# Queries made in the attention's last steps, pooling from normalised rows, and a reordered prologue with x loaded in nine pieces

## The diff under test

- x is loaded in nine pieces: group 0, groups 1 to 3, groups 4 to 7, and then six pieces of four groups from within the loop on the queue, each behind four context loads. VectorE waits for the next piece once in four steps, and not for all of x in step 3. The loads of `a_wq` and `a_wk` come last in the prologue.
- The queries are counted in half chunks (k = 0 to 15). Half chunks 0 to 2 are made in the last three steps of the attention and copied by ScalarE over rows of xn2T that are no longer needed; 3 to 5 are copied in the same way in `middle`, two of them made ahead of the state, and chunks 0 to 2 are then scaled in SBUF in one instruction each.
- Chunks 0 to 6 are pooled from the normalised rows with a constant mask, one iteration later than before; only chunk 7 is pooled from x with weights and a shift.
- VectorE reads the offsets of a tile for `combine` in two parts, the first ahead of the wait for the tile's last matmul, and not piece by piece.

```diff
+NCH = 8
+EARLY = 3
+MADE = 6
+
+
+def half_of(t, k):
+
+    return t[:, :].rearrange("p (j i d) -> p j i d", i=NCH, d=D)[:, 2 * (k % 2):2 * (k % 2) + 2, k // 2, :]
+
+
+def group_of(k, g):
+
+    return (2 * (k % 2) + g) * NCH + k // 2
...
+            pool.memset(m.pool_mask[:, :], 0.0).then_inc(m.masked, 1)
+            pool.wait_ge(m.masked, 1)
+            pool.tensor_copy(m.pool_mask[:, 0:(NCH - 1) * (T + GB)].rearrange("p (i n) -> p i n", n=T + GB)[:, :, 0:GB],
+                             m.batch_mask[:, :].unsqueeze(1).to_broadcast([P, NCH - 1, GB])).then_inc(m.masked, 1)
...
-            sp.dma_start(x_all[:, 0:XC * D].rearrange("p (g d) -> p g d", d=D), x_v[:, 0:XC, :]).then_inc(x_first, 16)
+
+            def load_x(g0, n, landed):
+                sp.dma_start(x_all[:, ds(g0 * D, n * D)].rearrange("p (g d) -> p g d", d=D),
+                             x_v[:, ds(g0, n), :]).then_inc(landed, 16)
+
             def load(g, r):
 
                 wait_for(sp, pv_ready, g - (NR - 1))
@@ -261,19 +285,24 @@
                 sp.dma_start(last_rows[r][:, :],
                              last_v[ds(g * GB, GB), :].unsqueeze(1).to_broadcast([GB, T, D])).then_inc(ctx_in[r], 16)
 
+            load_x(0, 1, x_first)
+            sp.dma_start(last_all[:, :], last_v).then_inc(last_in, 16)
             load(0, 0)
-            sp.dma_start(last_all[:, :], last_v).then_inc(last_in, 16)
-            for t, v in ((a_wv, w["a_wv"]), (m.a_wq, w["a_wq"]), (m.a_wk, w["a_wk"])):
-                sp.dma_start(t[:, :, :], by_chunk(v)).then_inc(w_in, 16)
-            for g in range(1, NR):
+            load_x(1, XC - 1, x_second)
+            load(1, 1)
+            sp.dma_start(a_wv[:, :, :], by_chunk(w["a_wv"])).then_inc(w_in, 16)
+            for g in range(2, NR):
                 load(g, g)
+            load_x(XC, XC, x_rest)
             m.load_router(sp)
-            for j in range(1, X_CHUNKS):
-                sp.dma_start(x_all[:, j * XC * D:(j + 1) * XC * D].rearrange("p (g d) -> p g d", d=D),
-                             x_v[:, j * XC:(j + 1) * XC, :]).then_inc(x_rest, 16)
-            with sp.Fori(1, NG // NR) as k:
+            for t, v in ((m.a_wq, w["a_wq"]), (m.a_wk, w["a_wk"])):
+                sp.dma_start(t[:, :, :], by_chunk(v)).then_inc(aq_in, 16)
+            with sp.Fori(1, NG // NR - 1) as k:
                 for r in range(NR):
                     load(k * NR + r, r)
+                load_x(k * NR + NR, XC, x_rest)
+            for g in range(NG - NR, NG):
+                load(g, g % NR)
...
-                    pe.wait_ge(last_in, 16)
-                    for dc in range(DC):
-                        last = turn(pe, psP[:, dc * P:(dc + 1) * P], last_all[:, dc * P:(dc + 1) * P], ident[:, :])
-                    last.then_inc(last_turned, 1)
-                    pe.wait_ge(w_in, 16 * W_LOADS)
+                    pe.wait_ge(w_in, 16)
...
+            def early(k, g):
+
+                wait_for(pe, early_copied, k - 1)
+                if k == 0 and g == 0:
+                    pe.wait_ge(aq_in, 32)
+                for dc in range(DC):
+                    last = pe.matmul(psC[k % 2][:, g * D:(g + 1) * D], xn2T[:, group_of(k, g) * DC + dc, :],
+                                     m.a_wq[:, dc, :], start=(dc == 0), stop=(dc == DC - 1))
+                if g == 1:
+                    last.then_inc(early_done, 1)
+
             def step(i, r, ahead, front, mid, back, last_one):
                 f, c, b, a = i, i - 1, i - 2, i - 3
                 even, odd = r % 2, (r + 1) % 2
                 rc = (r + NR - 1) % NR
+                drain = i - NG if isinstance(i, int) else -1
...
+                if drain == 1:
+                    early(1, 0)
...
+                    if isinstance(f, int) and f == 0:
+                        pe.wait_ge(last_in, 16)
+                        for dc in range(DC):
+                            last = turn(pe, psP[:, dc * P:(dc + 1) * P], last_all[:, dc * P:(dc + 1) * P], ident[:, :])
+                        last.then_inc(last_turned, 1)
...
+                if drain == 1:
+                    early(1, 1)
+                if drain == 2:
+                    early(2, 0)
+                    early(2, 1)
...
+                if drain == 0:
+                    early(0, 0)
+                    early(0, 1)
...
+                if isinstance(i, int) and i >= NG:
+                    k = i - NG
+                    act.wait_ge(early_done, k + 1)
+                    copy(half_of(m.xn2T, k), psC[k % 2].rearrange("p (g d) -> p g d", g=2)).then_inc(early_copied, 1)
...
+                if isinstance(i, int) and i == 0:
+                    dve.wait_ge(x_second, 16)
                 if isinstance(i, int) and i == NR - 1:
-                    dve.wait_ge(x_rest, 16 * (X_CHUNKS - 1))
                     dve.wait_ge(w_product_copied, 2)
                 if back:
...
+                    if r == NR - 1 and not (isinstance(i, int) and i < 0):
+                        wait_for(dve, x_rest, (i - r) * (16 // NR) + 16)
...
-        def queries(i):
-
-            for h in range(2):
-                wait_for(pe, q_scaled, 2 * i + h - 1)
-                for g in range(2):
-                    at = ((2 * h + g) * NCH + i) * DC
-                    for dc in range(DC):
-                        last = pe.matmul(psR[h][:, g * D:(g + 1) * D], xn2T[:, at + dc, :], m.a_wq[:, dc, :],
-                                         start=(dc == 0), stop=(dc == DC - 1))
-                last.then_inc(r_done, 1)
-
-        queries(0)
+        def queries(k):
+
+            if k - 2 < MADE:
+                wait_for(pe, r_copied, k - 1 - EARLY)
+            else:
+                pe.wait_ge(q_scaled, k - 1)
+            for g in range(2):
+                at = group_of(k, g) * DC
+                for dc in range(DC):
+                    last = pe.matmul(psR[k % 2][:, g * D:(g + 1) * D], xn2T[:, at + dc, :], m.a_wq[:, dc, :],
+                                     start=(dc == 0), stop=(dc == DC - 1))
+            last.then_inc(r_done, 1)
+
+        for k in range(EARLY, MADE - 1):
+            queries(k)
...
         def pool_rows(i):
-            pe.wait_ge(weights_done, i + 1)
+
+            pe.wait_ge(xn_done, C * i + C)
+            if i == 0:
+                pe.wait_ge(m.masked, 2)
+            for j in range(C):
+                pe.matmul(psPool[j * T:(j + 1) * T, :], m.pool_mask[:, i * T:(i + 1) * T], q_c[:, j, i, :],
+                          start=(i == 0), stop=False)
+
+        def pool_last_rows():
+
+            i = NCH - 1
+            pe.wait_ge(weights_done, 1)
             for src, dst, n, ready in ((bn2_c, psShift, 1, shift_done), (x_c, psPool, D, pool_done)):
                 for j in range(C):
-                    last = pe.matmul(dst[j * T:(j + 1) * T, :], pool_c[:, j, i, :], src[:, j, i, 0:n],
-                                     start=(i == 0), stop=(i == NCH - 1))
-                if i == NCH - 1:
-                    last.then_inc(ready, 1)
+                    last = pe.matmul(dst[j * T:(j + 1) * T, :], pool_last[:, j, :], src[:, j, i, 0:n],
+                                     start=(n == 1), stop=True)
+                last.then_inc(ready, 1)
...
-        queries(1)
-        queries(2)
-        for i in range(NCH):
-            if i + 3 < NCH:
-                queries(i + 3)
-            pool_rows(i)
-            if 1 <= i < NCH - 1:
+        for k in range(MADE - 1, MADE + 2):
+            queries(k)
+        for i in range(NCH - 1):
+            if 2 * i + MADE >= MADE + 2 and i + MADE // 2 < NCH:
+                queries(2 * i + MADE)
+                queries(2 * i + MADE + 1)
+            if i >= 1:
+                pool_rows(i - 1)
                 for h in range(2):
                     turn_rows(i - 1, h)
+        pool_rows(NCH - 2)
+        pool_last_rows()
...
+        for k in range(EARLY, MADE):
+            act.wait_ge(r_done, k - EARLY + 1)
+            act.activation(half_of(q_all, k), psR[k % 2].rearrange("p (g d) -> p g d", g=2), ACT.Copy).then_inc(r_copied, 1)
...
         def scale_q(i):
-            s = s_rows[:, :].rearrange("p (q t) -> p t q", q=QS).unsqueeze(1).to_broadcast([P, 2, T, QS])
+            s = lambda n: s_rows[:, :].rearrange("p (q t) -> p t q", q=QS).unsqueeze(1).to_broadcast([P, n, T, QS])
+            if 2 * i < MADE:
+                wait_for(dve, r_copied, 2 * i + 2 - EARLY)
+                q = q_c[:, :, i, :].rearrange("p g (t q) -> p g t q", q=QS)
+                dve.tensor_tensor(q, q, s(C), ALU.mult).then_inc(q_scaled, 2)
+                return
             for h in range(2):
-                dve.wait_ge(r_done, 2 * i + h + 1)
+                dve.wait_ge(r_done, 2 * i + h + 1 - EARLY)
                 dve.tensor_tensor(q_c[:, 2 * h:2 * h + 2, i, :].rearrange("p g (t q) -> p g t q", q=QS),
-                                  psR[h][:, :].rearrange("p (g t q) -> p g t q", g=2, q=QS), s, ALU.mult) \
```

(66 more changed lines are left out.)

## What the kernel has to compute

```python
# x: (128, 32, 256), ctx: (128, 257, 256), all float32
n = layernorm(x)                                   # 1: cross attention
k, v = split(ctx @ Wkv)
x = x + softmax((n @ Wq) k^T / 16) @ v
n = layernorm(x)                                   # 2: retention
Q, K, V = n @ Wq2, n @ Wk2, n @ Wv2
m = einsum('btd,bt->td', K, V.sum(-1))
S[t] = 0.96875 * S[t-1] + m[t]                     # a scan over t, S[0] = S[1]
x = x + reshaped(S) * Q
n = layernorm(x)                                   # 3: 8 experts, 3 per batch
pooled = n.mean(axis=1)
w = top3(softmax(tanh(pooled @ W1 + b1) @ W2 + b2))
x = n + sum_e w[e] * gelu(n @ Wa[e]) @ Wb[e]       # added to x, which is kept as read
```

## Where the time went without the edit

| what | before |
|---|---|
| median of 3 runs | 945.73 us |
| the profiled execution's own time | 946.02 us |
| its span in the trace | 944.3 us |
| TensorE matmul busy | 874.8 us (93%) |
| VectorE busy | 588.6 us (62%) |
| ScalarE busy | 530.4 us (56%) |
| GpSimd busy | 213.8 us (23%) |
| mean granted TensorE clock | 0.969 of full |

### Profiler output for the unedited kernel

One profiled execution on the slowest core, in us unless ns is written; L12 is line 12 of the kernel. 1 busy time (PEld: TensorE's weight loads), 2 busy tenths in 40 slices (PEclk: granted clock), 3 DMA queues, 4 the chain that ended last, 5 costly groups with the idle time before them and its releaser, 6 DMA issues.

```text
span 944.3 us, 20238 instructions
## 1 busy us (share of the span) xinstructions
PE 874.8 (93%) x5820; PEld 734.0 (78%) x5820; DVE 588.6 (62%) x1458; ACT 530.4 (56%) x1040; POOL 213.8 (23%) x627
## 2 busy tenths in 40 slices
PE   6799999999667569999999999999999999999995
PEld 4577777777456358888888888888888888899995
DVE  2477777777463565666565656555566676688755
ACT  4365656565113676565665556464666666677750
POOL 3123232322143123212110211222122221033300
PEclk9899999999888879999999999999999999999997
DMA  9855555552031067243434242432223323455574
GB/s 291 264 179 173 180 170 178 172 180 72 1 112 40 28 212 235 90 163 107 136 111 156 91 157 91 133 119 85 90 90 92 110 90 102 140 177 169 176 290 179
DMA packets 90922, 132.83 MB, mean 141 GB/s; under 512 B 3922, under 2 KB 54226, under 8 KB 90322
## 3 DMA queue, kind: packets, MB, share of 16 engines
q1 hardware_dynamic: 90834, 131.81, 42.7%
HBM read 123.41 MB, written 8.39 MB: 140 GB/s over the span
## 4 chain that ended last, share of the span: by engine, by line
PE 66%; DVE 3%; issue 2%; ACT 1%; DVEq 1%; DMA 1%; SPq 0%; ACTq 0%
PE pair L1313 27%; PE pair L1286 27%; PE pair L736 3%; PE pair L1320 3%; PE pair L1295 3%; PE pair L84 2%; DVE bn L876 1%; DMA own_b<-in_L_ffn_Wb_dram 1%; DVEq L1084 1%; DVE xn2T L865 1%; DVE x_rows L1377 1%; PE pair L751 0%; ACT xn2T L818 0%; DVE acc L1214 0%; ACT xnT L824 0%
## 5 line engine op out<-in xcount | busy, mean ns | idle before, releaser
L1249 DVE TENSOR_TENSOR h_lo<-pair,h_hi 128x512 fp32r<-128x512 f32 (+1 forms) x224 | 134.3, 602 | 126.2 <-ACT pair L1182 125.8
L1181 ACT ACTIVATE h_hi<-pair 128x512 fp32r<-128x512 f32 (+1 forms) x224 | 118.4, 528 | 166.6 <-PE pair L1286 166.4
L1092 POOL COPY cols<-xnT 128x64 f32 x368 | 109.9, 351 | 442.7 <-issue 442.7
L1313 PE MATMUL pair<-h_hi,wb_hi 128*128 128x512 f32 (+1 forms) x448 | 161.4, 360 | 2.0 <-DVE h_lo L1249 1.8
L1286 PE MATMUL pair<-x_hi,wa_hi 128*128 128x512 f32 (+1 forms) x448 | 160.2, 358 | 0.0
L1286 PE MATMUL pair<-x_lo,wa_hi 128*128 128x512 f32 (+1 forms) x448 | 159.1, 355 | 0.0
L1313 PE MATMUL pair<-h_lo,wb_hi 128*128 128x512 f32 (+1 forms) x448 | 159.0, 355 | 0.0
L1313 PE MATMUL pair<-h_hi,wb_lo 128*128 128x512 f32 (+1 forms) x448 | 159.0, 355 | 0.0
L1286 PE MATMUL pair<-x_hi,wa_lo 128*128 128x512 f32 (+1 forms) x448 | 159.0, 355 | 0.0
L1214 DVE SCALAR_TENSOR_TENSOR acc<-pair,slot_w,acc 128x64 f32 x408 | 91.7, 277 | 82.4 <-issue 39.6
L1182 ACT ACTIVATE pair<-pair 128x512 f32<-128x512 f32 (+1 forms) x224 | 117.7, 525 | 0.0
(11 more groups left out here) (202 smaller groups left out, 1238.5 us busy)
## 6 DMA issues: line engine op xcount, KB each, us to landing
acc<-in_ctx_dram SPq DMA_DIRECT2D x32, 1024.0 KB
raw_a<-in_L_ffn_Wa_dram SPq DMA_DIRECT2D x56, 512.0 KB, 3.6
raw_b<-in_L_ffn_Wb_dram SPq DMA_DIRECT2D x56, 512.0 KB, 3.8
own_a<-in_L_ffn_Wa_dram SPq DMA_DIRECT2D x16, 512.0 KB, 6.0
own_b<-in_L_ffn_Wb_dram SPq DMA_DIRECT2D x16, 512.0 KB, 7.2
x_all<-in_x_dram SPq DMA_DIRECT2D x8, 512.0 KB, 7.1
xnT<-in_ctx_dram SPq DMA_DIRECT2D x32, 128.0 KB
out_dram<-x_all SPq DMA_DIRECT2D x8, 512.0 KB, 2.9
```

The costliest lines, as they stand in the source:

```text
L1092: last = eng.tensor_copy(dst[:, :, (first + j) * T:(first + j + 1) * T], m.xnT[:, :, ds(v[j], T)])
L1181: act.activation(h_s[fc % 4][0][:, 0:n], hidden, ACT.Gelu_apprx_tanh).then_inc(gelu_done, 1)
L1249: dve.tensor_tensor(lo, psH[fc % 4][:, 0:size(t) * T], hi.bitcast(F32), ALU.subtract).then_inc(h_lo, 1)
L1313: last = pe.matmul(psZ[r][dc][:, 0:n], wb_s[q][a][:, fc, dc * P:(dc + 1) * P], h_s[fc % 4][b][:, 0:n], start=(fc == 0 and k == 0), stop=(f ...
```

## A guess before measuring

Three places outside the experts' tiles were taken to bound the kernel: prologue, retention and last tile. The terms 7 + 13 + 2.5 + 1.5 = 24 us gave a forecast of 922 us, range 914 to 932.

## On the chip

The kernel now needs 3.3% less time.

The changed kernel takes 913.94 us (median of 4 runs, 912.96 to 916.14). Its ratio to the kernel before is 0.9674, 95% interval 0.9646 to 0.9703. The saving is 31.8 us, where 24 us were forecast. The profiled execution took 912.96 us with a span of 911.3 us, 33.0 us less than the 944.3 us of before, and the mean granted TensorE clock went from 0.969 to 0.981.

A forecast was written before the change was run, and what follows sets the result against it.

The forecast's parts named there:

- The prologue: Before the loop: needing only one piece of x removes TensorE's 4.8 us stall and about 2 us of slow clock: 7 us.
- The retention: TensorE and VectorE work in turn; pooling one iteration later breaks this, shortening four to five periods by 3 us: 13 us.
- The queries ahead of the state: Behind the attention's idle drain: early work in the drain should keep the granted clock up: 2.5 us.
- Pooling the seventh chunk behind ScalarE: In the retention: chunk 6 waits for ScalarE's normalising, counted as nothing because the router's first product already waited for ScalarE.
- The last tile: At the kernel's end: offset reads in front of the four final additions move ahead of the wait or merge: 1.5 us.
- The way to a slower kernel: Loads of x stall TensorE some 4 us in seven loop rounds; retention stays in lockstep: 950 us, chance of slower 0.02.

## Afterwards

### Why the prediction was mostly right, and where its sizes were off

The main cause of the saving of 31.8 us is the order of the pooling in the retention, which alone gives about half of it. In the kernel before TensorE's program had the queries of chunk i + 3 in front of the pooling of chunk i, and VectorE's had the weights of that pooling behind the scaling of those queries, so that neither could run ahead. With the pooling one iteration later and nothing else changed, the old kernel went from 946.52 to 931.28 us (ratio 0.9845, 0.9805 to 0.9885). With the pooling moved back in the new kernel, it went from 913.94 to 951.25 us, and lost more than everything that the change brings; there the ring is longer than the old one, because the new pooling also waits for ScalarE.

The forecast was 922 us with a range of 914 to 932. The measured 913.94 us lie at the very edge of that range: the mechanisms in the sum were right, most of its terms were too small, the retention's above all, one loss was counted as nothing, and one gain was not in the sum.

The Trainium skill, PSUM — Partial Sum Buffer, section Engine vs sequencer instructions, says that matmuls start and complete in program order and that VectorE's queue is strictly first in, first out. The traces agree: in the kernel before TensorE idled 2.9 to 4.2 us ahead of each of the five poolings that waited for weights, and behind the first four of them stood queries for later chunks.

Point by point:

- The prologue, forecast at 7 us by taking away a wait for all of x: right. TensorE waited 4.80 us in step 3 behind VectorE's wait for all of x, and ran at a lower clock afterwards. Step 3's scores and step 4's lay 13.36 us apart and now lie 6.73 apart, 6.6 us less. A new wait of 1.45 us for a_wv makes step 3 0.4 us late, which leaves 6.2. With all of x loaded ahead of the loop and the full wait put back, the new kernel took 923.08 us, and with the same loads but without that wait 918.14.
- The retention, forecast at 13 us from four to five periods, each shortened by 3: the mechanism was right and this is the term that was most too small. It measured 19.4 us from the state to the moments of chunk 7 (57.79 to 38.42). The four long gaps between the moments fell from 10.3, 9.7, 9.7 and 11.0 us to 7.2, 3.7, 6.4 and 6.6, by 4.2 on average. I had put TensorE's work for a chunk at 6.3 us at full clock; where the new kernel repeats it without a wait, pooling, turning and queries take 5.1 us (269.52 to 274.58). And I had left out what the clock gives back: for 30 us of the old retention (266 to 296) it was granted at 0.83, and a chunk's queries took 4.0 to 4.9 us, where at a clock of 1.00 they take 3.6, so that removing the idle time also removes that. The order alone gave 15.6 us (57.79 to 42.23), with only the two half chunks of before ready at the state. The other 3.8 came with the rest of the change to this stage: more queries ready, the wider scaling and the pooling with the mask, which were not run apart. Of them 2.4 lie between the state and the first moments (9.7 to 7.4 us), and are there also when the same five half chunks are ready but none was made in the attention (7.3 us).
- The queries ahead of the state, forecast at 2.5 us by a clock kept up in the attention's last steps: right, 3.3 us (8.31 to 5.04). The first sixteen matmuls took 3.54 us for 6.38. The early queries lengthened the attention's end by 0.7 us, which I had not put in the sum. Without them the new kernel took 922.80 us, 8.9 more, and its state came 6.1 us later; most of the rest lies behind the pooled rows, in slower matmuls, and was not traced to a cause.
- Pooling the seventh chunk behind ScalarE, counted as nothing because the router waited for ScalarE anyway: a small miss, and that step was wrong. The pooled rows come 7.56 us after the start of the last moments, for 6.04 before. ScalarE does set this: in the new kernel without early queries TensorE was faster there, and waited 1.1 us for ScalarE ahead of this pooling, and the rows came after 7.53 us all the same.
- The last tile, forecast at 1.5 us by offsets read ahead: right in cause, low in size. The four additions end 1.7 us sooner after the last matmul. The turns behind them then run at the full clock: granted 1.00 in the 5.5 us from their start, against 0.50 before. So the end is 2.3 us shorter.
- What the sum did not have at all: nine tiles of 8 slots are 3.4 us shorter. I had placed the change's effect outside the experts' tiles, since TensorE is busy there for over 9 tenths; but VectorE, with its reads of offsets on the chain, set the pace in these tiles. With the offsets alone changed in the old kernel this stretch is equally short (105.76 us for 109.15), and the kernel takes 939.76 us for 946.52. A further 1.2 us, between the pooled rows and the first tile of 16 slots, was not traced in full; 0.6 of it is a shorter load of own_b on the chain (5.83 us for 6.42).
- The way to a slower kernel, that loads of x among the context loads hold TensorE up in the loop, did not happen: the steps from 50 us to 220 us keep TensorE busy for 167.0 us of 170, as before (167.1).

The clock at the end, in windows of the kernel before and then of the kernel after (additions; turns):

```profile
924.69:928.04 3.35, 0.00 (x0) 0.00 (x0) 1.13 (x4) 0.00 (x0) 0.00 (x0) 0.83 0.02 5
928.04:933.50 5.46, 5.41 (x26) 5.42 (x27) 3.46 (x5) 0.00 (x0) 0.00 (x0) 0.50 0.27 107
```

```profile
894.00:895.70 1.70, 0.00 (x0) 0.00 (x0) 1.13 (x4) 0.00 (x0) 0.00 (x0) 1.00 0.00 0
895.70:901.20 5.50, 5.49 (x48) 5.49 (x49) 4.67 (x8) 0.00 (x0) 0.00 (x0) 1.00 0.47 183
```

The columns are PE, PEld, DVE, ACT and POOL busy, the granted clock, the DMA share and GB/s. After 3.35 us without matmuls TensorE did 26 transposes in 5.4 us at its lower level, 1.2 GHz; after 1.70 us without matmuls it did 48 in 5.5 us at 2.4 GHz. The Trainium skill, TensorE: Matmul & The Clock Gate, section What's actually happening, names the same two levels, the lower one for an idle array; these rows agree.

### What to carry to other kernels

When two engines are each busy for half to two thirds of a stretch and their work starts at even intervals, write down each engine's order for one period and look for a ring; moving one short item a single iteration later can be worth more than all that is made faster in it. Price such a ring with the clock: the idle time that it leaves on TensorE also slows the matmuls in it, so breaking it gives more than the idle time, and closing it costs more. Reads of offsets into registers count as no busy time but take VectorE's time; look for them on the chain of waits even where TensorE looks full.

### What the runs showed of the hardware

- A wait of TensorE for 1.45 us (for a_wv) was followed by matmuls at full speed (scores in 1.08 us), and one of 2.27 us at the same place in another kernel by matmuls at the lower clock (scores in 1.94 us). A pause of 1.7 us before the final turns left the clock at 1.00, one of 3.35 us was followed by 0.50. But the length of the wait does not decide it alone: one of 1.84 us ahead of the first tile of 8 slots, equal in six traces, was followed by products at full speed in two and by products at the lower clock in four (1.28 us for six products that take 0.72). That was worth 1.5 us in kernels whose program is the same there.
- Reading the eight offsets of a tile into registers in four pieces between the additions, and not all ahead of them, cost some 0.4 us a tile (3.4 us in nine tiles), though the page shows TensorE busy for over 9 tenths there.
